# First image of a fused group norm and linear attention: three small steps of the k-v pipeline moved to later places

## What was changed

In the first 60 steps POOL, ACT, DVE and PE each take some operations of an earlier step than before: in step w DVE adds the bias of w, sums the squares of w-1 and takes the reciprocal of w-2; POOL scales v of w-2 ahead of the deviations of w-1; ACT takes the root of w-1 in step w; PE accumulates step s-4 ahead of projecting step s, where it accumulated s-3. From step 60 on the order is that of before.

```diff
 # POOL
             for w in range(STEPS + 1):
-                if w >= 1:
-                    sigmas(w - 1)
+                if w <= SINGLY:
+                    low(w + 2)
+                    if w >= 2:
+                        scale_v(w - 2)
+                    if w >= 1:
+                        sigmas(w - 1)
+                    continue
+                if w == SINGLY + 1:
+                    scale_v(w - 2)
+                sigmas(w - 1)
                 if w + 2 < STEPS:
                     low(w + 2)
-                if w >= 1:
-                    scale_v(w - 1)
+                scale_v(w - 1)
 # ACT
+                if w == SINGLY:
+                    roots(w - 1)
                 if w < STEPS:
                     squares(w)
...
-                if w < STEPS:
+                if 1 <= w < SINGLY:
+                    roots(w - 1)
+                if SINGLY <= w < STEPS:
                     roots(w)
 # DVE
                 if w < STEPS:
                     add_bias(w)
-                if 1 <= w <= STEPS:
+                if 1 <= w <= SINGLY:
+                    sum_squares(w - 1)
+                if 2 <= w <= SINGLY:
+                    invert(w - 2)
+                if SINGLY <= w <= STEPS:
                     invert(w - 1)
...
-                if w < STEPS:
+                if SINGLY <= w < STEPS:
                     sum_squares(w)
 # PE
-                if ACC < s <= SINGLY + ACC:
-                    accumulate(s - ACC - 1, 1)
+                if ACC + 2 <= s < SINGLY + ACC + 2:
+                    accumulate(s - ACC - 2, 1)
                 if s < STEPS:
                     project(s, 0)
```

## What the kernel has to compute

```python
# x: 8 x 256 x 128 x 128, fp32; 16 heads of 16; N = 16384 pixels
def _conv_ref(x, w_qkv, b_qkv, kln_w, kln_b, vln_w, vln_b):
    qkv = jnp.einsum('bchw,oc->bhwo', x, w_qkv) + b_qkv
    qkv = qkv.reshape(b, n, HEADS, -1)
    q, k, v = jnp.split(qkv, 3, axis=-1)
    k = _layernorm(k, kln_w, kln_b)      # std with ddof=1, eps added to the std
    v = _layernorm(v, vln_w, vln_b)
    kv = jnp.einsum('bnhd,bnhe->bhde', k, v) / n
    out = jnp.einsum('bnhd,bhde->bnhe', q, kv)
    return out.reshape(b, h, w, c).transpose(0, 3, 1, 2)
...
x = x + _conv_ref(_gn(x), w_qkv, b_qkv, kln_w, kln_b, vln_w, vln_b)   # _gn: group norm, 32 groups
```

## Where the time went without the edit

| what | value |
|---|---|
| time, median of three runs | 2246.17 us (2246.07 to 2246.84) |
| the profiled execution: time / span | 2246.39 us / 2244.7 us |
| busy over the span: PE, DVE, ACT, POOL | 96%, 74%, 73%, 64% |
| busy from 200 to 220 us (first image): PE, DVE, ACT, POOL | 17.89, 19.14, 14.82, 16.45 of 20 us |
| busy from 400 to 500 us (second image): PE, DVE, ACT, POOL | 99.79, 79.35, 78.06, 67.38 of 100 us |
| bias additions begin (us) at 208.53, 211.82, 215.11, 218.40 | 3.29 us apart |
| bias additions around a step with two chunks | 251.99 to 255.64, 3.65 us |
| one chunk of statistics (L545), mean | 0.646 us; two take 1.23 us |
| granted TensorE clock from 200 to 220 us | 1.00 |

### One profiled run, no edit

How to read it: one execution, slowest core, us unless ns; L and a number is a source line. 1 busy time by engine, 2 the same in 40 slices (tenths; PEclk the granted TensorE clock), 3 DMA queues, 4 the chain that set the end, 5 groups by cost and what they waited for, 6 DMA issues and landing times.

```text
span 2244.7 us, 62613 instructions
## 1 busy us (share of the span) xinstructions
PE 2149.9 (96%) x25932; PEld 1084.8 (48%) x25932; DVE 1668.5 (74%) x2251; ACT 1636.6 (73%) x2594; POOL 1428.2 (64%) x2069
## 2 busy tenths in 40 slices
PE   2888899999999999999999999999999999999999
PEld 1344445545545454455554455454555555554444
DVE  6899988787877868877787777778687786666610
ACT  0577777777777777777777777777777777777745
POOL 1578776666666666666666666666666666666610
PEclk9999999999999999999999999999999999999999
DMA  9233246664566646665566655666456663343335
GB/s 333 58 92 94 86 127 205 210 212 156 176 211 217 193 134 218 209 209 173 164 208 209 200 162 183 198 208 213 151 184 212 207 193 120 132 132 128 114 136 202
DMA packets 206523, 391.32 MB, mean 174 GB/s; under 512 B 20640, under 2 KB 21920, under 8 KB 206240
## 3 DMA queue, kind: packets, MB, share of 16 engines
q1 hardware_dynamic: 203520, 385.95, 53.0%
q10 hardware_dynamic: 2720, 1.38, 0.3%
HBM read 253.04 MB, written 134.22 MB: 173 GB/s over the span
## 4 chain that ended last, share of the span: by engine, by line
PE 79%; DVE 11%; ACT 3%; POOL 3%; issue 2%; DMA 1%; ACTq 1%; SPq 0%; POOLq 0%; DVEq 0%
PE prod L709 15%; PE prod L711 15%; PE prod L710 15%; PE blend L744 10%; PE blend L745 9%; PE blend L746 9%; PE acc L727 6%; DVE kv L593 4%; DVE sigma L601 4%; ACT sq L444 3%; DVE stats L513 1%; DVE stats L545 1%; POOL ring L358 1%; DMA xa<-in_x 1%; POOL kv L374 1%
## 5 line engine op out<-in xcount | busy, mean ns | idle before, releaser
L593 DVE TENSOR_TENSOR kv<-prod,bias 128x960 f32<-128x960 f32 x512 | 591.6, 1156 | 290.9 <-PE acc L727 153.4
L444 ACT ACTIVATE sq<-kv 128x960 f32<-128x960 f32 x512 | 513.8, 1003 | 344.8 <-DVE kv L593 334.8
L709 PE MATMUL prod<-w_hi,ring 128*128 128x480 f16 x2048 | 750.3, 366 | 0.9 <-POOL ring L358 0.7
L710 PE MATMUL prod<-w_lo,ring 128*128 128x480 f16 x2048 | 749.6, 366 | 1.2 <-issue 1.2
L711 PE MATMUL prod<-w_hi,ring 128*128 128x480 f16 x2048 | 749.7, 366 | 1.2 <-issue 1.2
L601 DVE TENSOR_REDUCE sigma<-sq 128x64 f32<-128x960 f32 x512 | 588.1, 1149 | 150.5 <-ACT sq L444 144.0
L374 POOL TENSOR_TENSOR kv<-kv,sig_kv 128x512 f32<-128x512 f32 x512 | 542.4, 1059 | 83.6 <-DVE sig_kv L607 82.6
L358 POOL TENSOR_TENSOR ring<-xa,ring 128x512 f16<-128x512 f32 x448 | 519.4, 1159 | 0.0
L363 POOL TENSOR_TENSOR kv<-sigma,eps_h 128x64 f32<-128x64 f32 x512 | 167.1, 326 | 535.4 <-ACT sigma L450 535.4
L462 ACT ACTIVATE o_sb<-blend,shift,out_scale 128x512 f32<-128x512 f32 x480 | 366.2, 763 | 38.2 <-PE blend L746 26.6
L744 PE MATMUL blend<-ring,m_hi 128*128 128x512 f16 x1024 | 389.7, 381 | 2.8 <-DVE m_lo L624 2.8
(11 more groups left out here) (105 smaller groups left out, 1074.9 us busy)
## 6 DMA issues: line engine op xcount, KB each, us to landing
out<-o_sb SPq DMA_DIRECT2D x480, 256.0 KB, 3.4
xs<-in_x SPq DMA_DIRECT2D x448, 256.0 KB, 3.3
xa<-in_x SPq DMA_DIRECT2D x224, 512.0 KB, 4.1
ring<-in_x SPq DMA_DIRECT2D x16, 1024.0 KB, 15.0
out<-xs SPq DMA_DIRECT2D x32, 256.0 KB, 2.0
ring<-in_L_conv_w_qkv ACTq DMA_DIRECT2D x1, 768.0 KB, 16.6
ring<-in_tables ACTq DMA_DIRECT2D x1, 190.0 KB, 6.5
tab<-in_tables ACTq DMA_DIRECT2D x1, 128.0 KB, 3.4
```

Source lines behind the costliest of these rows:

```text
L444: nc.scalar.activation(sq[:, :].rearrange("p (t h j) -> p t h j", t=GT, j=J), kv[:, s % KVS, :, :, 0:J], ACT.Square).then_inc(squared, 1)
L593: dve.tensor_tensor(kv[:, s % KVS, :, :, 0:J], prod[:, 2 * (s % 2):2 * (s % 2) + 2, 0:KV].rearrange("p t (h j) -> p t h j", j=J), bias[:, ...
L709: pe.matmul(o, hi, w_hi[:, a, :], start=a == 0, stop=False)
L710: pe.matmul(o, hi, w_lo[:, a, :], start=False, stop=False)
```

## Expected

The prediction took the first image to be bound by a loop through PE's accumulation at the old pace; with 2.3 us lost at step 60 and 1.2 us given back at the start, about 2 us slower: 2248 us, range 2240 to 2254.

## Timing with the edit

The edit hardly moved the run time (+0.39%).

The changed kernel takes 2255.23 us (median of 6 runs, 2252.48 to 2256.11), the kernel before 2246.25 us beside it (median of 6, 2244.29 to 2246.84). The ratio is 1.0039, 95% interval 1.0029 to 1.0049: slower by about 9 us, outside the forecast range of 2240 to 2254.

The account below looks back on a forecast made before the run.

Parts of the forecast that it names:

- new loop: First image: reciprocal, v scaling, accumulation, projection, bias addition would close at 6.67 us per two steps, 3.33 us a step, the old pace.
- the join: At step 60, where the two schedules meet: the second reciprocal waits for POOL, an estimated 2.3 us lost once.
- the steady step: First-image steps under the change: 3.33 us each, the old pace, with two-chunk steps adding about 0.04 us on average.
- the first four steps: Start of the first image: with no sums to wait for, these steps give back about 1.2 us.
- the loop of addition, squares and sum: First image before the change: bias addition, squares on ACT and sum set 3.29 us a step; the change opens it.
- DVE alone: Rival on the faster side: DVE's own work decides the first image's pace, time about 2232 us; faster given 0.22.
- POOL's low-half subtraction still running when the reciprocal lands: Strongest way to slower, in the first image: loop becomes 3.40 us, time ends at 2252 us; slower given 0.31.

## Looking back

### Why the prediction was wrong: a new loop found and sized, the clock behind PE's waits left out

**The outcome and its main cause.** The change made the kernel 9 us slower, 2255.23 against 2246.25 us. About half of that, 4.6 us of the 9.2 us in the profiled execution, is TensorE at 1.2 GHz behind two waits of the first image: the wait for the first scaled v grew from 1.81 to 2.12 us, the wait for the folded rows of step 12 from 1.58 to 2.91 us, and behind them the granted clock was 0.51 and 0.50 for some microseconds, where it had been 1.00. With PE kept busy in just these waits by 20 matmuls whose result nobody reads, the clock stayed at 1.00 and the first image's end moved forward by 4.38 and 4.65 us in two executions. The other half is the schedule: 2.3 us at the join of the two orders at step 60, and 2.3 us net from the rest of the first image.

**Where the prediction failed: the sum stopped short.** It added up the steady step, the join and the first four steps and came to about 2 us. It put at nothing the two places where PE's wait for others is longest, the first accumulation and the row spreading ahead of step 12, and took the clock for constant. Without the clock these places still cost 1.0 us (steps 3 to 4) and 1.3 us (steps 10 to 12), seen in the execution with the waits filled; with the clock they cost 2.64 and 4.29 us. Without the clock's 4.6 us the change would have ended at an estimated 2251 us, inside the forecast range. The folded rows of step 12 came later for two reasons: DVE now sums the squares ahead of the small instructions that fold the rows (0.91 us), and these instructions met POOL at worse moments, the last of them taking 1.18 us for 0.28 us (0.84 us for the whole chain). The row spreading began 6.04 us after addition 10, before 4.28 us. The gain of the opening steps, forecast at 1.2 us and measured at 1.77 us, is of the same kind: PE and DVE run ahead, until PE meets the first accumulation and waits there.

**The new loop was right.** The prediction said that opening the loop of addition, squares and sum would close another: reciprocal, v scaling, accumulation, projection, bias addition, 6.67 us for two steps. It measured 6.77 us. The difference is handoffs: 0.09 us from reciprocal to v scaling, 0.05 us from there to the accumulation and 0.10 us from projection to addition make 0.24 us, where the prediction had 0.1 us (and its own terms add up to 6.65 us). Over steps 12 to 60 a step took 3.41 us, against 3.38 us before and about 3.37 us forecast for steps with statistics, which is 1.45 us in all. That this loop and no other set the pace is shown by accumulating one step later still: 2.92 us a step, DVE busy all the time, and 2235.37 us. The rival of the prediction, DVE alone at about 2232 us, was thus only one more step of lag away. Its other rival, POOL's low-half subtraction still running when the reciprocal lands, did not lengthen the loop: the v scaling began 0.09 and 0.08 us behind the end of the reciprocal in two steps in a row.

**The join was right.** A single loss of an estimated 2.3 us was forecast where the schedules meet at step 60, with the second reciprocal waiting for POOL. The step took 5.59 us for 3.29 us, 2.30 us more, and the reciprocal waited 1.83 us for POOL.

**What the time itself shows of the clock.** A single execution is not the median, and the profiled one, at a mean granted clock of 0.996, is among the three lowest of the six. Over the timed runs this clock was 0.9967 after (6 runs) against 0.9981 before (16 runs of a later comparison); the difference (0.0015 before rounding) is an estimated 3.3 us of work lost in 2250 us, near the 4.6 us of the trace. With the waits filled the time was 2253.2 and 2254.0 us on two chips, ratios 1.0027 and 1.0031, and the clock 0.998; the same 20 matmuls put into the kernel before cost 1.9 us, ratio 1.0009. The difference, 0.0018 to 0.0022 or 4.0 to 4.9 us, is an estimate of the change without its clock losses, if the matmuls cost both kernels the same; it agrees with the 4.5 us of the trace. Less directly: against the same matmuls put at the start-up, with both waits left empty, the filled run was 2.6 us faster, but the two intervals (1.0026 to 1.0051 and 1.0016 to 1.0038) overlap. So the clock's share of the first image is shown for the profiled execution, while its share of the median rests on these differences and is uncertain by some 3 us.

**The page on the clock.** The Trainium skill, "TensorE: Matmul & The Clock Gate", Part 1 (The HAM clock gate), says that a TensorE that has stood idle runs at 1.2 GHz until it has been busy for a while, and that the moment of the switch varies from run to run of the same kernel. The traces agree with the first: 0.51 and 0.50 behind two waits, and 1.00 a few microseconds of work later. On the second they come near: behind the same wait of 2.12 us the clock was 0.51 in the changed kernel and 1.00 in one that differs only by 20 matmuls during the start-up. Had the prediction taken this as a rival, the price was in its reach: a projection of 12 matmuls at half the clock takes an estimated 2.4 us longer (12 starts, 0.2 us apart in the trace, each doubled), and a wait of PE was already there in the kernel before.

### What to carry to other kernels

When a reordering frees one engine, follow the next loop to its end and count how many steps it may span: here four steps of lag left it closed at the old pace, while five, which the five k-v buffers allow, made the kernel 0.49% faster than the kernel before (with 12 unread matmuls in the wait before step 12). A sum over steady steps is not the time: price the places where the schedules meet, and look at every long wait of PE, with the granted clock behind it, before calling a change neutral.

### What the runs showed of the hardware that was not expected

- The clock behind the same wait differs between executions, here of the changed kernel and of the same with 20 matmuls more during the start-up: behind 2.12 us of idle it was 0.51 from 85 to 88 us in the first and 1.00 in the second, and behind 2.91 us it was 0.50 from 116 to 122 us in the first, while in the second it was 0.70 to 0.73 and back at 1.00 by 119 us.
- A DVE write of 128x128 fp32 that took 0.28 us alone took 1.18 us when it began 0.11 us behind an instruction of POOL, and ended with it (116.15 against 116.07 us); in all five runs of the changed order it took 1.18 us. The Trainium skill, "SBUF — State Buffer", Who interferes with whom, says that DVE and POOL share a pair of ports, which a tensor_scalar of DVE may take, and that whoever comes first holds it for the whole instruction; the rows agree, but that it was the ports was not tested.
- Twenty unread matmuls, put where PE had only waited, made the kernel before 1.9 us slower (ratio 1.0009, interval 1.0000 to 1.0018, so at the edge of the noise), though its first image ended only 0.27 us later. The rest is lost in small pieces in later images; in all four runs with 20 such matmuls some of these lie ahead of additions 134, 202 and 250, with PE idle for 0.5 to 1.05 us and no wait that the trace shows. Why was not tested.
